# One main expert's work moves into the recurrence, and K's and V's front is cut into halves

## The chip, the cores and the metric

The kernel runs on one core of a Trainium2 chip. The metric is device microseconds of one execution. TensorE (PE) multiplies matrices into PSUM, VectorE (DVE), ScalarE (ACT) and GpSimd (POOL) work elementwise, SyncE (SP) issues most transfers. Each engine runs its own queue in order; semaphores tie the queues together.

## What is computed

Eight sequences of 256 tokens of width 128 go through two layers. Only the first one's parts matter here:

```python
xn = layernorm(x)
q, k = silu(causal_conv4(xn @ Wq)), silu(causal_conv4(xn @ Wk)); v = silu(causal_conv4(xn @ Wv))
beta = sigmoid(xn @ Wb)
# per chunk of 32 tokens and head (4 heads of 32):
A = strict_lower((k * beta) @ k.T);  Ainv = inverse(I + A)
u, w = Ainv @ (v * beta), Ainv @ (k * beta)
# recurrence over the 8 chunks of a sequence, all sequences and heads at once:
u_t = u_i - w_i @ S
o_i = q_i @ S + lower(q_i @ k_i.T) @ u_t
S   = S + k_i.T @ u_t
# statistics of short FIR(v), long FIR(v), o and v, together with xn, go into a gate MLP:
h1 = gelu(concat(xn, stats) @ W1 + b1)          # xn @ W1[:128] are the "token products"
# feed-forward: a main expert for every token, and two routed experts per sequence
main = gelu(xn @ W1m + b1m) @ W2m + b2m
probs = softmax(mean(xn) @ w_gate + b_gate);  top 2 of 8
x = x + mixture + alpha * main + (1 - alpha) * routed
```

A second layer (attention and a ternary linear map) follows.

## The kernel before, in words

The whole program is written by hand, one block per engine, with counted semaphores. Everything of the eight sequences (NB = 8) is held at once, 2048 tokens wide. PSUM is eight banks, PA (0 to 3) and PB (4 to 7).

*Front.* PE transposes the normalised tokens in four groups (L1604), ACT copies each to `xnT` (L1150), and K's projection runs group by group behind that (L1611), then Q's (`project`, L1616). For K, ACT waits for all four products and writes the newest convolution tap over the full width (`newest_tap`, L1155); DVE adds the three older taps (`convolve`, L1318); ACT applies Silu (L1161); PE transposes K to chunks (L1623); norms and the scaled K follow on DVE and ACT. The same two steps serve Q. For V, PE projects all four groups into PB (L1616 again), ACT copies them to `y0` (L1179), makes the four taps as products (L1181, L1184), and POOL adds them (L1049). Then PE forms the products for A in two halves of eight groups of chunks (L1665), ACT and DVE copy them out, PE transposes them so that each partition holds one inverse (L1672), and DVE scales them by beta (L1366).

In DVE's queue, ahead of L1366, stand `token_mean` (L1353) and `temperature_in` (L1357 to L1360), which the routing and the gate need later.

*Inverses and main experts.* DVE inverts all the 32x32 matrices at once by 31 steps of two instructions (L1374, L1376); its scratch `tmp` is `hT[:, 0]`. Beside it PE and ACT make the windows for the long FIR, its products, and then the main expert for the sequences 0 to 6 in turn (`main_up` L1711, GELU on ACT L1231, `main_down` L1728, `main_copy` L1222). When the inverses (`G_done`) and the main experts' GELUs are done, PE transposes the inverses (L1744), DVE copies them (L837), and PE forms U and W (L1764). Into that loop the main expert of the last sequence, number 7, is set by hand (`last_main_up` L1718, then `main_down(NB - 1)`).

*Recurrence.* Eight steps (n = 0 to 7). In each, PE forms w S (L1787) and q S (L1793), DVE subtracts from U (L1486), PE forms the state's increment (L1800) and the local output (L1808), DVE adds the increment to the state (L1498, in step 0 a copy, L1500) and writes the output (L1503). The next step's w S waits for the state. PE fills the end of steps 0 to 5 with token products of one chunk each (L1815, 256 columns, into bank 5), which ACT copies out (L892); the last two chunks are done together in step 7 (L1817, 512 columns). DVE sets statistics (L1404 to L1407) and the routing (`gate_logit` L1427 to L1430, `top_two` L1434 to L1438) between; POOL adds up other statistics in `tree_sum` (L1087) until step 3. The transposes of the statistics (L1833) and the gate follow.

Of the kernel before, what the change touches and what calls it, by code (L numbers as in the profile page):

```python
# [82 lines left out]
def attention_mix_kernel(nc, inp, out):  # L83
    ctx = ExitStack()
    with ctx:
# [711 lines left out]
        gate_x_piece = ps[:, 5, 0:NB * C]  # L797
        PIECES_INSIDE = NCH - 2
# [79 lines left out]
        def scalar_gates_and_experts(act):  # L878
# [23 lines left out]
            act.wait_ge(gate_x_in_ps, PIECES_INSIDE + 1)  # L902
            act.copy(xw[:, NB * C * PIECES_INSIDE:], ps[:, 5, :]).then_inc(gate_x_done, 1)
# [101 lines left out]
        def _(pool):  # L1005
# [40 lines left out]
            pool.wait_ge(newest_tap_done, 4)  # L1046
# [95 lines left out]
        def _(act):  # L1142
# [8 lines left out]
            act.wait_ge(proj_w_in, 64)  # L1151

            def newest_tap(projection, i, y, bank):
                act.wait_ge(proj_in_ps, projection + 1)
                act.activation(y[:].rearrange("p b l -> p (b l)"), flat(bank), ACT.Copy,  # L1155
                               scale=conv_w[:, i, TAPS - 1:TAPS]).then_inc(newest_tap_done, 1)

            newest_tap(0, 0, y0, PB)
            newest_tap(1, 2, y1, PA)
# [10 lines left out]
            act.wait_ge(proj_in_ps, 3)  # L1170
# [7 lines left out]
            act.wait_ge(proj_in_ps, 4)  # L1178
            act.copy(y0[:].rearrange("p b l -> p (b l)"), flat(PB)).then_inc(newest_tap_done, 1)  # L1179
            act.wait_ge(newest_tap_done, 3)  # L1180
# [38 lines left out]
            def main_copy(b):  # L1219

                act.wait_ge(main_y_in_ps, b + 1)
# [3 lines left out]
            for b in range(NB):  # L1225
                if b < NB - 1:
# [7 lines left out]
                if b:  # L1234
                    if b == 1:
                        act.wait_ge(log_temp_ready, 1)
                    main_copy(b - 1)
# [5 lines left out]
            for half in range(2):  # L1243
                act.wait_ge(main_up_in_ps, NB + half)
# [8 lines left out]
            main_copy(NB - 1)  # L1253
# [16 lines left out]
        def _(dve):  # L1270
# [43 lines left out]
            def convolve(n, i, y, bank):  # L1314
                dve.wait_ge(newest_tap_done, n + 1)
                p3 = flat(bank).rearrange("p (b l) -> p b l", b=NB)
# [6 lines left out]
                ins.then_inc(conv_done, 1)  # L1323

            convolve(0, 0, y0, PB)
            convolve(1, 2, y1, PA)

# [97 lines left out]
            def gate_logit():  # L1425
# [4 lines left out]
                dve.tensor_scalar(choice[:, 0:8], choice[:, 0:8], choice[:, 8:9], None, ALU.subtract).then_inc(choice_logits_done, 1)  # L1430

            def top_two():
# [3 lines left out]
                link(dve.tensor_scalar(choice[:, 0:8], choice[:, 0:8], choice[:, 8:9], None, ALU.mult))  # L1436
# [81 lines left out]
            for u in range(NB):  # L1518
                dve.wait_ge(gate_stats_in_ps, u + 1)
                if u == 0:  # L1520
                    dve.wait_ge(gate_x_done, PIECES_INSIDE + 1)
# [70 lines left out]
        def _(pe):  # L1592
# [19 lines left out]
            ins.then_inc(proj_in_ps, 1)  # L1612
# [39 lines left out]
            project(wqkv[:, 1, :], PB)  # L1652

            pe.wait_ge(chunks_done, 2)
            pe.wait_ge(silu_done, 2)
            for half, bank in enumerate((PA, PB)):
                if half:
                    pe.wait_ge(newest_tap_done, 3)
                for gg in range(NG // 2):
                    g = NG // 2 * half + gg  # L1660
# [61 lines left out]
            def main_down(b):  # L1722
                pe.wait_ge(main_up_done, b + 1)
                if b >= 4:
                    pe.wait_ge(main_y_done, b - 3)
# [5 lines left out]

            pe.wait_ge(long_tokens_done, 2)
            for b in range(NB):
                if b < NB - 1:
                    main_up(b)
                if b:
                    main_down(b - 1)

            pe.wait_ge(G_done, 1)
            pe.wait_ge(main_up_done, NB - 1)  # L1740
# [266 lines left out]
```

## Time and profile before

| | us |
|---|---|
| median of 3 runs | 442.12 |
| lowest and highest | 441.88, 443.01 |
| the profiled execution's own time | 442.68 |
| its span, first to last instruction | 440.9 |
| mean granted PE clock | 0.923 |

The span lies inside the time; 1.8 us are around it. In the profile, lines such as L1808 are lines of the kernel before, "PEld" is PE's loading of weights, and PEclk is the share of the full 2.4 GHz that was granted: 1.00, or 0.50, which is 1.2 GHz.

### The profile page before, as it was taken

To read this page: it belongs to the slowest core of one execution; us is meant where nothing else is said; L and a number is where in the kernel's file an instruction comes from. 1 tells how busy PE (TensorE), PEld (TensorE's weight loads), DVE (VectorE), ACT (ScalarE), POOL (GpSimd) and SP (SyncE) were. 2 spreads that over 40 slices of the span, in tenths; PEclk is the share of its full clock that TensorE was granted. 3 is DMA by queue.
4 is the path that set the end of the run, shared out by engine and by line. 5 is a ranking of instruction groups with operands and counts; after the bars stand their busy time and mean duration, and the time that the engine had idled before them with its cause. 6 is when DMAs were issued, how large, how long until landed. Compare 5 with 4: busy or idle time off the path is not lost.

```text
span 440.9 us, 11719 instructions
## 1 busy us (share of the span) xinstructions
PE 367.8 (83%) x4875; PEld 268.9 (61%) x4875; DVE 291.7 (66%) x510; ACT 250.6 (57%) x399; POOL 184.2 (42%) x209
## 2 busy tenths in 40 slices
PE   0925847677998897989699999977999999999994
PEld 0412546676988776842378887864566666656552
DVE  4497149999969788756586712177777777786311
ACT  1357497868578830236844843310777677676771
POOL 3920082891044695036033997643444524200100
PEclk9979967799999866866999999999899999999999
DMA  7980000004000000071204433222122222220000
GB/s 213 220 160 0 3 4 0 2 3 95 1 1 4 3 6 4 3 266 47 70 27 154 158 104 115 54 58 56 49 55 62 56 64 61 55 61 14 16 13 12
DMA packets 41345, 25.94 MB, mean 59 GB/s; under 512 B 20532, under 2 KB 38477, under 8 KB 41165
## 3 DMA queue, kind: packets, MB, share of 16 engines
q1 hardware_dynamic: 39013, 24.20, 20.3%
q10 hardware_dynamic: 2280, 0.99, 0.9%
q8 instruction: 38, 0.62, 0.6%
q14 instruction: 14, 0.11, 0.1%
HBM read 16.53 MB, written 1.05 MB: 40 GB/s over the span
## 4 chain that ended last, share of the span: by engine, by line
PE 65%; ACT 14%; DVE 12%; POOL 4%; issue 3%; DMA 2%; POOLq 0%; ACTq 0%; DVEq 0%
PE ps L575 7%; PE ps L548 7%; PE ps L1898 6%; PE ps L1881 5%; PE ps L563 5%; PE ps L1728 3%; PE ps L518 2%; PE ps L1808 2%; POOL arena L1049 2%; PE ps L1711 2%; PE ps L535 2%; DVE arena L1318 2%; PE ps L1864 1%; PE ps L1894 1%; PE ps L1695 1%
## 5 line engine op out<-in xcount | busy, mean ns | idle before, releaser
L690 DVE TENSOR_REDUCE arena<-ps 128x2 f32<-128x512 f32 x128 | 82.5, 685 | 24.8 <-PE ps L548 24.2
L629 ACT ACTIVATE arena<-ps 128x512 f32<-128x512 f32 x128 | 72.0, 600 | 25.3 <-PE ps L563 20.7
L548 PE MATMUL ps<-arena 96*128 96x256 bf16 x256 | 48.6, 276 | 3.7 <-DVE arena L690 3.6
L563 PE MATMUL ps<-arena 99*128 99x256 bf16 x256 | 47.9, 274 | 1.2 <-DMA arena<-arena 0.9
L575 PE MATMUL ps<-arena 128*9 128x256 f32 x512 | 33.7, 380 | 1.4 <-ACT arena L629 1.0
L548 PEld LDWEIGHTS ps<-arena 96*128 96x128 bf16 x256 | 20.7, 99 | 20.9 <-DVE arena L690 12.6
L563 PEld LDWEIGHTS ps<-arena 99*128 99x128 bf16 x256 | 24.0, 98 | 8.0 <-ACT arena L629 2.8
L1374 DVE TENSOR_TENSOR hT<-arena 128x62 f32<-128x62 f32 (+15 forms) x31 | 27.8, 898 | 1.1
L1118 POOL TENSOR_SCALAR arena<-arena,gall 128x512 f32<-128x512 f32 x10 | 18.6, 1862 | 19.8 <-DMA arena<-in_experts 19.8
L1376 DVE TENSOR_TENSOR arena<-arena,hT 128x62 f32<-128x62 f32 (+15 forms) x31 | 24.1, 777 | 1.1
L735 POOL TENSOR_SCALAR arena<-arena 128x32 bf16<-128x32 f32 x8 | 2.4, 301 | 49.4 <-DVE arena L690 49.4
L1087 POOL TENSOR_TENSOR arena<-arena 128x1024 f32<-128x1024 f32 (+4 forms) x20 | 20.3, 1014 | 3.6 <-ACT arena L1261 2.1
L1881 PE MATMUL ps<-xnT,arena 128*128 128x256 f32 x80 | 20.6, 380 | 0.2 <-ACT hT L927 0.2
L575 PEld LDWEIGHTS ps<-arena 128*9 128x9 f32 x512 | 10.9, 90 | 15.3 <-ACT arena L629 4.5
L1068 POOL TENSOR_TENSOR y<-y,arena 128x2040 f32<-128x2040 f32 (+1 forms) x2 | 8.6, 4324 | 25.1 <-DVE arena L1376 25.1
L1623 PE MATMUL ps<-ident,arena 128*128 128x128 f32 x64 | 11.2, 348 | 8.8 <-ACT arena L1161 7.8
L1728 PE MATMUL ps<-wm,arena 128*128 128x128 f32 x128 | 15.8, 277 | 3.0 <-ACT arena L1231 3.0
L927 ACT ACTIVATE arena<-ps,arena 128x256 f32<-128x256 f32 x24 | 10.1, 471 | 14.3 <-PE ps L1881 14.3
L1049 POOL TENSOR_TENSOR arena<-arena,X 128x2040 f32<-128x2040 f32 x1 | 4.5, 4519 | 32.0 <-ACT X L1184 32.0
L1728 PEld LDWEIGHTS ps<-wm,arena 128*128 128x128 f32 x128 | 15.3, 192 | 3.8 <-ACT arena L1231 3.4
L1623 PEld LDWEIGHTS ps<-ident,arena 128*128 128x128 f32 x64 | 10.0, 183 | 10.1 <-issue 10.0
L615 ACT COPY arena<-ps 128x256 f32<-128x256 f32 x32 | 11.9, 373 | 6.5 <-PE ps L575 5.8
(329 smaller groups left out, 906.1 us busy)
## 6 DMA issues: line engine op xcount, KB each, us to landing
arena<-arena SPq DMA_DIRECT2D x176, 32.0 KB
arena<-in_experts SPq DMA_DIRECT2D x10, 514.0 KB, 4.5
arena<-in_frev SPq DMA_DIRECT2D x16, 256.0 KB, 4.8
we<-in_experts SPq DMA_DIRECT2D x6, 514.0 KB, 4.5
X<-in_x SPq DMA_DIRECT2D x2, 512.0 KB, 5.1
arena<-arena SPq DMA_DIRECT2D x16, 64.0 KB, 2.0
y<-in_x SPq DMA_DIRECT2D x1, 1024.0 KB, 4.8
out_dram<-k_sl SPq DMA_DIRECT2D x8, 128.0 KB, 1.9
```

Of the source, the lines that this page charges most:

```text
L548: ins = pe.matmul(ps_first[:, u % 2, L * t:L * t + L], KT[0:PAD_ROWS, b % 3, h, P * t:P * t + P], QT[0:PAD_ROWS, b % 3, h, :], start=True, ...
L563: ins = pe.matmul(ps_scores[:, u % 3, L * t:L * t + L], KT[0:PAD_ROWS + MROWS, b % 3, h, P * t:P * t + P], QT[0:PAD_ROWS + MROWS, b % 3, h ...
L575: ins = pe.matmul(ps_out[32 * jj:32 * jj + DS + 1, :], V1[:, b % 5, t, head_of(4 * g + jj), :], E1[:, (4 * g + jj) % 8, t, :], start=(t == ...
L629: act.activation(E1[:, u % 8].rearrange("p t q -> p (t q)"), ps_scores[:, u % 3, :], ACT.Exp, scale=DS ** -0.5).then_inc(l1_exp_done, 1)
L690: dve.reduce_max(row_max[:, b % 2, :, h], ps_first[:, u % 2, :].rearrange("p (t k) -> p t k", t=2), axis=AX.X).then_inc(l1_max_done, 1)
L1087: pool.tensor_tensor(to, values[:, :, 0:w], values[:, :, w:2 * w], ALU.add).then_inc(trees_done, 1)
L1374: link(dve.tensor_tensor(t, bc(A_prob[:, s, :, w:].rearrange("p q c -> p c q"), 3, w), bc(G[:, s, :, 0:w], 1, m), ALU.mult))
L1376: ins = dve.tensor_tensor(G[:, w:, :, 0:w], G[:, w:, :, 0:w], t, ALU.subtract)
L1623: ins = pe.transpose(bank[:, g // 4, P * (g % 4):P * (g % 4) + P], chunk_tile(src, n, bh), ident[:])
L1728: ins = pe.matmul(PB[:, b % 4, D * t:D * t + D], main_h[:, b % 2, k, P * t:P * t + P], main_expert[:, HID + NBLK + P * k:HID + NBLK + P * ...
L1881: ins = pe.matmul(ffn_h[:, u % 2, L * (k % 2):L * (k % 2) + L], expert(b, e)[:, P * k:P * k + P], xnT[:, b, :], start=True, stop=True)
L1898: ins = pe.matmul(yt, hidden_of(b)[:, e, k, P * t:P * t + P], expert(b, e)[:, HID + NBLK + P * k:HID + NBLK + P * k + P], start=False, sto ...
```

## The change

K's newest tap is written in two halves (sequences 0 to 3 and 4 to 7), the first as soon as two of the four products are done, between the third and the fourth copy of `xnT`; DVE's older taps go by the same halves. V's projection is split: two groups ahead of the products for A, the other two after a quarter of these; `y0` is copied in halves.

The main expert of sequence 6 (LATE) leaves the row of main experts. In the recurrence, steps 0 and 1 each form half of its up part and steps 2 and 3 each half of its down part, in bank 5, with GELU and the copy on ACT in the steps' turn; its hidden values lie in `hT[:, 0]`. Sequence 7 (FILLER) stays in the U and W loop. The token products go to steps 4 to 7, two chunks (512 columns) each. Three waits (small weights, W's transposed copy, the masked local products) move from ahead of step 0 to behind its state product. The choice's Exp on ACT moves from step 1 to step 2. In `gate_logit` and `top_two`, one `tensor_scalar` each becomes a `tensor_tensor` with the per-row value broadcast. Semaphore counts follow.

```diff
-        gate_x_piece = ps[:, 5, 0:NB * C]
-        PIECES_INSIDE = NCH - 2
+        LATE, FILLER = NB - 2, NB - 1
+        main_piece = gate_x_piece = ps[:, 5, :]
+        late_h = hT[:, 0]
...
             for n in range(NCH):
-                if n == 1:
+                if n == 2:
                     act.wait_ge(choice_logits_done, 1)
...
-                if n < PIECES_INSIDE:
-                    act.wait_ge(gate_x_in_ps, n + 1)
-                    act.copy(xw[:, NB * C * n:NB * C * n + NB * C], gate_x_piece).then_inc(gate_x_done, 1)
+                if n < 2:
+                    act.wait_ge(main_up_in_ps, LATE + 3 + n)
+                    for k in (2 * n, 2 * n + 1):
+                        ins = act.activation(late_h[:, k, :], main_piece[:, L * (k % 2):L * (k % 2) + L],
+                                             ACT.Gelu_apprx_tanh, bias=main_expert[:, HID + k:HID + k + 1])
+                    ins.then_inc(main_up_done, 1)
+                if n == 3:
+                    act.wait_ge(main_y_in_ps, NB)
+                    act.activation(main_y[:, 2 * LATE:2 * LATE + 2, :].rearrange("p t d -> p (t d)"), main_piece[:, 0:2 * D],
+                                   ACT.Copy, scale=alph[:, 1:2]).then_inc(main_y_done, 1)
+                if 4 <= n < NCH - 1:
+                    act.wait_ge(gate_x_in_ps, n - 3)
+                    act.copy(xw[:, 512 * (n - 4):512 * (n - 4) + 512], gate_x_piece).then_inc(gate_x_done, 1)
...
-            newest_tap(0, 0, y0, PB)
-            newest_tap(1, 2, y1, PA)
+                if i >= 2:
+                    half = i - 2
+                    act.wait_ge(proj_w_in, 64)
+                    act.wait_ge(proj_in_ps, half + 1)
+                    act.activation(y0[:, 4 * half:4 * half + 4, :].rearrange("p b l -> p (b l)"), flat(PB[:, 2 * half:2 * half + 2, :]),
+                                   ACT.Copy, scale=conv_w[:, 0, TAPS - 1:TAPS]).then_inc(newest_tap_done, 1)
...
-            act.copy(y0[:].rearrange("p b l -> p (b l)"), flat(PB)).then_inc(newest_tap_done, 1)
+            for half in range(2):
+                act.wait_ge(proj_in_ps, 5 + half)
+                act.copy(y0[:, 4 * half:4 * half + 4, :].rearrange("p b l -> p (b l)"), flat(PB[:, 2 * half:2 * half + 2, :])).then_inc(newest_tap_done, 1)
...
-            for b in range(NB):
-                if b < NB - 1:
+            for b in range(LATE + 1):
+                if b < LATE:
                     act.wait_ge(main_up_in_ps, b + 1)
...
-            convolve(0, 0, y0, PB)
-            convolve(1, 2, y1, PA)
+            convolve(0, 0, y0, PB, slice(0, 4), False)
+            convolve(1, 0, y0, PB, slice(4, 8), True)
+            convolve(2, 2, y1, PA, slice(0, 8), True)
...
-                dve.tensor_scalar(choice[:, 0:8], choice[:, 0:8], choice[:, 8:9], None, ALU.subtract).then_inc(choice_logits_done, 1)
+                dve.tensor_tensor(choice[:, 0:8], choice[:, 0:8], choice[:, 8:9].broadcast_to([NB, NE]), ALU.subtract).then_inc(choice_logits_done, 1)
...
-                link(dve.tensor_scalar(choice[:, 0:8], choice[:, 0:8], choice[:, 8:9], None, ALU.mult))
+                link(dve.tensor_tensor(choice[:, 0:8], choice[:, 0:8], choice[:, 8:9].broadcast_to([NB, NE]), ALU.mult))
...
-            project(wqkv[:, 1, :], PB)
+            project_v(0)
+            project_v(1)
...
                 for gg in range(NG // 2):
+                    if gg == NG // 4 and not half:
+                        project_v(2)
+                        project_v(3)
...
+            def late_main_piece(r):
+                if r == 1:
+                    pe.wait_ge(main_up_done, LATE + 2)
+                if r < 2:
+                    for k in (2 * r, 2 * r + 1):
+                        ins = pe.matmul(main_piece[:, L * (k % 2):L * (k % 2) + L], main_expert[:, P * k:P * k + P],
+                                        xnT[:, LATE, :], start=True, stop=True)
+                    ins.then_inc(main_up_in_ps, 1)
+                else:
+                    t = r - 2
+                    pe.wait_ge(main_up_done, LATE + 3)
+                    for k in range(NBLK):
+                        ins = pe.matmul(main_piece[:, D * t:D * t + D], late_h[:, k, P * t:P * t + P],
+                                        main_expert[:, HID + NBLK + P * k:HID + NBLK + P * k + P], start=(k == 0), stop=(k == NBLK - 1))
+                    if t:
+                        ins.then_inc(main_y_in_ps, 1)
...
                 if g == NG // 2:
-                    main_down(NB - 1)
-                    pe.wait_ge(main_y_done, NB - 1)
+                    main_down(FILLER, LATE)
...
-            pe.wait_ge(WT_done, 2)
-            pe.wait_ge(local_masked, 1)
             for n in range(NCH):
...
+                if n == 0:
+                    pe.wait_ge(WT_done, 2)
+                    pe.wait_ge(local_masked, 1)
+                    pe.wait_ge(small_w_in, 16 * 17)
...
-                if n < PIECES_INSIDE:
-                    pe.matmul(gate_x_piece, w1x[:], xc[:, n], start=True, stop=True).then_inc(gate_x_in_ps, 1)
-                if n == NCH - 1:
-                    pe.matmul(ps[:, 5, :], w1x[:], xc[:, PIECES_INSIDE:NCH], start=True, stop=True).then_inc(gate_x_in_ps, 1)
+                if n < 4:
+                    late_main_piece(n)
+                else:
+                    j = n - 4
+                    if j:
+                        pe.wait_ge(gate_x_done, j)
+                    else:
+                        pe.wait_ge(main_y_done, NB)
+                    pe.matmul(gate_x_piece, w1x[:], xc[:, 2 * j:2 * j + 2], start=True, stop=True).then_inc(gate_x_in_ps, 1)
```

## Rows read from the trace of the kernel before

**Rows 1.** The page's part 4, shares of the chain that ended last

```profile
PE 65%; ACT 14%; DVE 12%; POOL 4%; issue 3%; DMA 2%; POOLq 0%; ACTq 0%; DVEq 0%
```

**Rows 2.** The chain in order of time, whole span: start us, us, what

```profile
20.46 1.98 ACT arena L1155
...
29.57 1.92 ACT arena L1161
...
50.98 1.88 ACT arena L1179
...
126.52 3.90 PE ps L1744 x128
```

**Rows 3.** Timeline 0 to 62: start us, us, instruction, [idle before]

```profile
16.12 1.91 PE L1611 MATMUL ps<-xnT,wqkv 128*128 128x512 f32 x2
...
18.59 0.59 ACT L1150 COPY xnT<-ps 128x512 f32<-128x512 f32 x1 [1.64 <-PE ps L1604]
...
22.46 7.07 DVE L1318 SCALAR_TENSOR_TENSOR arena<-ps,cw,arena 128x2040 f32<-128x2040 f32 x3 [6.08 <-ACT arena L1155]
...
25.81 1.28 ACT L1161 ACT_TABLE_LOAD   x1
...
47.19 3.70 PE L1616 MATMUL ps<-xnT,wqkv 128*128 128x512 f32 x8
...
55.25 1.49 PE L1665 MATMUL ps<-arena 32*32 32x64 f32 x128 [1.80 <-issue]
```

**Rows 4.** Timeline 62 to 130, inverses and main experts

```profile
65.39 3.76 POOL L1049 TENSOR_TENSOR arena<-arena,y 128x2024 f32<-128x2024 f32 x1
...
67.81 1.37 DVE L1359 TENSOR_TENSOR bcst<-bcst 128x16 f32<-128x16 f32 x1
...
69.30 2.28 DVE L1366 TENSOR_TENSOR arena<-ps,beta_p 128x2048 f32<-128x2048 f32 x1
...
122.64 3.87 PE L1728 MATMUL ps<-wm,arena 128*128 128x128 f32 x32
...
125.41 0.22 DVE L1376 TENSOR_TENSOR arena<-arena,hT 128x62 f32<-128x62 f32 x1
```

**Rows 5.** Timeline 126 to 160, up to the recurrence's second step

```profile
130.33 1.13 PE L1718 MATMUL ps<-xnT,wm 128*128 128x256 f32 x4
...
132.90 0.84 ACT L1246 ACTIVATE arena<-ps,wm 128x256 f32<-128x256 f32 x2
...
149.77 0.89 PE L1800 MATMUL ps<-arena,k_sl 32*32 32x32 f32 x62 [1.52 <-DVE arena L1473]
...
150.83 1.72 DVE L1500 COPY arena<-ps 32x256 f32<-32x256 f32 x4 [0.86 <-PE ps L1800]
...
152.82 1.91 ACT L882 ACTIVATE arena<-arena 128x2048 f32<-128x2048 f32 x1
...
158.36 1.22 PE L1815 MATMUL ps<-xnT,w1x 128*128 128x256 f32 x2
```

**Rows 6.** Timeline 160 to 197, recurrence

```profile
165.39 1.96 DVE L1436 TENSOR_SCALAR gw<-gw 8x8 f32<-8x8 f32 x1
...
188.39 2.08 PE L1817 MATMUL ps<-xnT,w1x 128*128 128x512 f32 x2
```

**Rows 7.** Two stretches of the recurrence: busy us by engine, PEclk, DMA

```profile
151.19:161.43 10.24, 10.23 (x245) 7.81 (x243) 7.22 (x20) 6.29 (x8) 9.53 (x10) 0.50 0.02 6
...
168.26:178.50 10.24, 8.05 (x227) 6.38 (x228) 7.26 (x22) 1.11 (x3) 3.71 (x11) 0.50 0.01 3
```

**Rows 8.** Steps 1, 4 and 6 of the recurrence, the same columns

```profile
153.46:159.51 6.05, 6.04 (x165) 4.82 (x164) 4.71 (x12) 3.33 (x5) 5.50 (x8) 0.50 0.03 8
...
170.45:176.30 5.85, 5.85 (x162) 4.67 (x162) 4.09 (x12) 0.42 (x1) 1.89 (x7) 0.50 0.02 6
...
180.83:184.76 3.93, 3.53 (x164) 3.06 (x163) 3.52 (x10) 0.71 (x2) 0.00 (x0) 1.00 0.01 4
```

**Rows 9.** Timeline of POOL, 165.0 to 167.2

```profile
164.96 2.37 POOL L1087 TENSOR_TENSOR arena<-arena 128x1024 f32<-128x1024 f32 x1
```

More of the change, by code:

```diff
@@ L1150, in _ @@
                 act.copy(xnT[:, 2 * i:2 * i + 2, :], PA[:, i, :]).then_inc(xnT_done, 1)
[L1151 to L1156, printed above, removed]
-            newest_tap(0, 0, y0, PB)
-            newest_tap(1, 2, y1, PA)
+                if i >= 2:
[4 more added lines that the diff above has]
+                                   ACT.Copy, scale=conv_w[:, 0, TAPS - 1:TAPS]).then_inc(newest_tap_done, 1)
+            act.wait_ge(proj_in_ps, 3)
+            act.activation(y1[:].rearrange("p b l -> p (b l)"), flat(PA), ACT.Copy,
+                           scale=conv_w[:, 2, TAPS - 1:TAPS]).then_inc(newest_tap_done, 1)
             act.wait_ge(conv_done, 1)
@@ L1243, in _ @@
             for half in range(2):
-                act.wait_ge(main_up_in_ps, NB + half)
+                act.wait_ge(main_up_in_ps, LATE + 1 + half)
                 for k in (2 * half, 2 * half + 1):
@@ L1312, in _, with convolve @@
                     normalise(dve, i - 1, DVE_TILES, xn_done)
-            def convolve(n, i, y, bank):
+            def convolve(n, i, y, bank, bs, done):
                 dve.wait_ge(newest_tap_done, n + 1)
-                p3 = flat(bank).rearrange("p (b l) -> p b l", b=NB)
+                p3 = flat(bank).rearrange("p (b l) -> p b l", b=NB)[:, bs]
+                y = y[:, bs]
                 for s in range(1, TAPS):
@@ L1520, in _ @@
                 if u == 0:
-                    dve.wait_ge(gate_x_done, PIECES_INSIDE + 1)
+                    dve.wait_ge(gate_x_done, 4)
                 if u >= 4:
@@ L1651, in _, with project_v @@
             pe.wait_ge(knT_done, 2)
-            project(wqkv[:, 1, :], PB)
+            def project_v(j):
+                ins = pe.matmul(PB[:, j, :], wqkv[:, 1, :], xnT[:, 2 * j:2 * j + 2, :], start=True, stop=True)
+                if j % 2:
+                    ins.then_inc(proj_in_ps, 1)
+            project_v(0)
+            project_v(1)
             pe.wait_ge(chunks_done, 2)
@@ L1720, in last_main_up, with main_down @@
                 ins.then_inc(main_up_in_ps, 1)
[L1722 to L1725, printed above, removed]
+            def main_down(b, place):
+                pe.wait_ge(main_up_done, place + 1)
+                if place >= 4:
+                    pe.wait_ge(main_y_done, place - 3)
                 for t in range(2):
@@ L1730, in main_down @@
                 ins.then_inc(main_y_in_ps, 1)
+            def late_main_piece(r):
[14 more added lines that the diff above has]
+                        ins.then_inc(main_y_in_ps, 1)
             pe.wait_ge(long_tokens_done, 2)
-            for b in range(NB):
-                if b < NB - 1:
+            for b in range(LATE + 1):
+                if b < LATE:
                     main_up(b)
                 if b:
-                    main_down(b - 1)
+                    main_down(b - 1, b - 1)
             pe.wait_ge(G_done, 1)
-            pe.wait_ge(main_up_done, NB - 1)
+            pe.wait_ge(main_up_done, LATE)
             for c in range(C):
@@ L1747, in _ @@
                     ins.then_inc(GT_in_ps, 1)
-            pe.wait_ge(main_y_done, NB - 2)
+            pe.wait_ge(main_y_done, LATE)
             last_main_up(0)
```

34 lines of the change are left out of this document (16 added, 18 removed).

## The prediction

> **What bounds the kernel now.** I read the page's chain of work first [rows 1]: TensorE (PE) carries 65% of it, ScalarE (ACT) 14%, VectorE (DVE) 12%. Then the chain in order of time [rows 2], to see where it leaves PE: in the first 55 us it runs over ACT and DVE, from K's newest tap (20.46) to K's Silu (29.57) and, later, over V's copy into y0 (50.98) and GpSimd's (POOL's) V convolution. Then the timeline of three stretches [rows 3 to 6]: the front, the inverses with the main experts beside them, and the recurrence. Last the clock and the length of the recurrence's steps [rows 7, 8].
>
> Two things are to be seen. First, the inverses on DVE (71.6 to 125.63) and the main experts on PE (end 126.51) finish 0.9 us apart [rows 4]; the transposes of G (L1744) start at 126.52 [rows 2], when both are done. Shortening one alone is worth at most that 0.9. Second, the recurrence is not a PE stage of one speed: a step at granted clock 0.50 (1.2 GHz) took 5.85 us with PE busy throughout, one at 1.00 (2.4 GHz) took 3.93 with PE busy 3.53 [rows 8].
>
> **K's front, part by part.** K's first two products end at 18.03 [rows 3], so the first half tap, half of 1.98 [rows 2], runs 18.1 to 19.1. The fourth xnT copy, which began at 18.59 [rows 3], is queued behind it on ACT and begins at 19.1, so it, the last K product and all of Q come 0.5 later. DVE's taps are 7.07 for three over the whole [rows 3]; two halves cost that plus some 0.3 of fixed cost, so 19.1 + 7.4 + waits = 26.8 instead of 29.53. That is 2.7 saved, but ACT must first do Q's tap and load Silu's table, which ended at 27.09 [rows 3] and comes 0.5 later: 27.6. Silu starts there instead of at 29.57: **1.95 saved**, and everything behind it up to the V projection moves as one.
>
> **V in two halves.** Eight V instructions took 3.70 [rows 3]. Now four of them (1.95), then half of the first A bank (128 instructions; the row at 55.25 has 128 in 1.49), then the other four (1.85): V is complete 5.3 after its start instead of 3.7. The second half's copy needs only half of the 1.88 [rows 2], so y0 is ready at 6.25 against 5.67: **0.55 given back**. ACT's V products, and POOL's three adds behind them, move by -1.4 net. PE's A products gain: they start 1.7 earlier against V, and as they stand in "issue" gaps like the 1.80 [rows 3], I let their end move by that 1.7 as well.
>
> **Start of the inverses.** DVE's L1359, a small sum with both inputs in SBUF, began at 67.81 and ended at 69.18, just after POOL's third add (65.39 + 3.76 = 69.15) [rows 4]: it stood behind POOL's instruction. L1366 is queued behind it and the inverses behind that. New arrival of L1359: 67.81 - 1.95 - 1.7 = 64.15; new start of the third add: 65.39 - 1.4 = 64.0. A near tie. If L1359 loses, as 0.15 says, the inverses start 1.4 earlier; if it wins, L1366 runs beside the add and the gain grows by something between 0 and 3.5, of which I take 1.9, since ACT's copies of A stay behind its V products. In the sum: lost, -1.4, so G is done at 124.2.
>
> **One main expert less.** One expert's two halves leave PE's stretch: the down part is half of 3.87 [rows 4], the up part twice 1.13 less pipeline fill, 1.8 [rows 5]. PE ends at 126.51 - 3.7 - 1.4 = 121.4 and then waits for G. The transposes start at 124.3 instead of 126.5: **2.2 saved**, no more, because DVE's inverses are what is late next. Between there and the recurrence nothing is removed; GELU's table is ready earlier on ACT, but DVE's queue of sums sets that stage's end. The wait of main_y_done that goes from the U, W loop had long been met; at nothing. PE's new 2.8 us of idleness may cost clock: before 149.77 it had been idle 1.52 [rows 5], and from 151.19 the clock was 0.50 [rows 7]. The L1744 transposes took 3.90 at 1.00 [rows 2], so the price is 0 to 3.9; I carry 0 in the sum and this in the range.
>
> **Recurrence, start.** The wait for W's transposed copies moves behind the first state products: PE idled 1.52 there and DVE's first state copy 0.86 [rows 5]. Saved: **0.9**.
>
> **Recurrence, products.** Steps 0 to 5 had a 256-column product (1.22 at half clock), step 6 none, step 7 one of 512 columns, 2.08 at half clock [rows 5, 6]. Now steps 0 to 3 have half an up or half a down part (1.13 for the up part by L1718, about 1.0 once PE is full) and steps 4 to 7 a 512-column one. So a full-clock step is 3.53 + 1.0 = 4.5 and a half-clock step 5.85 + 2.08 - 1.22 = 6.7 [rows 5, 6, 8]; the six steps from 153.46 to 184.76 averaged 5.2 [rows 8].
>
> Work is added to every step, so the clock decides. The two half-clock stretches of [rows 7] began after PE had idled: before 149.77, and behind L1436's 1.96 at 165.39 [rows 6]. The change shortens the first pause and fills part of the second, and step 6, the one without a product, gets one. So I expect mostly full clock. The Trainium skill (TensorE: Matmul & The Clock Gate, Part 1) says the same: the throttled state is the default, and activity releases it.
>
> A new wait: step 1's main piece waits for step 0's GELU, which stands on ACT behind L882 (ends 154.73), a table load of 1.28 and a pair of activations of 0.84 [rows 3, 5]: 156.85 on the old clock of this stage. Queued behind that piece is step 2's first product, on which DVE waits. Counted from the stage's old times, step 1 starts at 151.95 instead of 153.46 (0.9 from above, 0.6 from clock), step 2 at 157.9, step 3 adds 5.9 (its DVE stall remains in part), the four others 4.5 each. Step 7 starts at 181.8 against 184.76: **3.0 saved** at full clock; each half-clock step gives back 2.2. I take half a step: 1.0 back, **2.0 saved**. Step 7 and its statistics are set by DVE; unchanged.
>
> **The two routing instructions.** L1430 and L1436 become sums with both inputs in SBUF. L1436's 1.96 ended with POOL's instruction (164.96 + 2.37) [rows 6, 9], as L1359's 1.37 did [rows 4], and L1359 is of the new kind. So I count nothing; the bounds are 0 and the whole 1.96. The Trainium skill (SBUF — State Buffer, Who interferes with whom) has the rule: a VectorE instruction with two SBUF inputs contends with a GpSimd instruction that reads SBUF. By it this edit saves 0, without it up to 1.96; L1359's row agrees.
>
> **Sum.** -2.2 (transposes) - 2.0 (recurrence) = -4.2 on a span of 440.9, whose execution took 442.68: 438.5. That execution lies 0.56 above the median of 442.12, so the median comes to **437.9**.
>
> **Rivals.**
> 1. *The clock keeps its old pattern* (two steps of six at half): -2.2 - 3.0 + 2 x 2.2 = -0.8, 441.3. For it: the 32-wide products that fill most of a step stay as they are. Against: twice the wide product in each step.
> 2. *Slower: half clock through most of the recurrence.* The doubled products run at 1.2 GHz and every step becomes PE's, 6.7. The point is 2.4 half-clock steps of six; with four, +3.6, 445.7. What could do it: the wait for GELU in step 1 idles PE as L1436 did, and the clock falls there.
> 3. *L1359 slips ahead of POOL's third add and the clock stays full*: -4.1 - 3.0 = -7.1, 435.0; if the routing instructions are freed too, 433.0. For it: a margin of 0.15.
> 4. *The front does nothing for the end*: GELU, or the transposes at half clock after the idle 2.8, take back the 2.2: -2.0 + up to 1.7, 440 to 442. It lies within the ranges above.
>
> **How the numbers follow.** Chances: forecast 0.48 (own range 435.5 to 440.0), rival 3 0.20, rivals 1 and 4 together 0.20, rival 2 0.12. A difference under 0.3% (1.3 us) can't be told from no change here. Below 440.8 lie the forecast, rival 3 and under half of rivals 1 and 4: 0.75. Within: 0.13. Above 443.4: 0.12. The range 432.5 to 443.0 leaves out the far end of rival 3 and most of rival 2.
>
> **What would show it.** K's Silu at about 27.6; y0's second copy ending near 51.5; L1359 ending together with POOL's third add; L1744 starting near 124.3 with PE idle before it; the first state products before W's transposed copy ends; the steps' lengths, 4.5 at clock 1.00 and 6.7 at 0.50, and fewer than two of them at 0.50; L1430 or L1436 still ending with a POOL sum. The prediction is wrong if the transposes don't move by 2, or if three steps or more run at half clock.

## The result, and the profile after

The changed kernel is slower: 449.93 us (448.14 to 451.47, four executions) against 442.56 (441.88 to 444.50, four) for the kernel before, ratio 1.0171, 95% interval 1.0124 to 1.0217. In a later series twelve executions of it gave 445.56 (441.47 to 451.75) against 443.19 of 35, ratio 1.0043 (0.9997 to 1.009). So by the ratios it loses 0.4 to 1.7%; the second interval just reaches no change, and the first four executions were on the slow side of its spread. The forecast of 437.9 and its range, to 443.0, miss both medians; the sign is wrong too. Medians below are over all executions, while ratios leave out those more than 1.5% above the fastest of their kernel (16 of 31 of the kernel before beside e1 to e4, none of e6 and e7), so the two can differ.

The profiled execution took 451.47, its span is 449.7 (before 440.9). The page's part 4, the shares of the chain that ended last, answers to [rows 1]: TensorE's share stays near where it was, VectorE's goes from 12% to 22%, since the inverses now stand in the chain in place of ACT's passes (14% to 8%) and the main experts.

```profile
PE 62%; DVE 22%; ACT 8%; issue 4%; POOL 2%; DMA 2%; ACTq 0%; POOLq 0%; DVEq 0%
```

The chain in order of time (start us, us, what) answers to [rows 2]: first K's tap and Silu, then the transposes of G, then the start of the recurrence, which is to be read slowly.

```profile
17.75 1.11 ACT arena L1166
...
27.26 1.92 ACT arena L1172
...
125.69 5.52 PE ps L1787 x128
...
152.21 1.80 ACT arena L882
154.00 1.80 ACT arena L883
155.80 0.02 issue
155.82 1.28 ACT L894
157.10 0.01 issue
157.12 0.84 ACT hT L894 x2
157.95 0.32 ACT arena L910
158.27 0.02 issue
158.29 0.42 DVE arena L1422
158.71 0.31 DVE arena L1513
```

From 152.21 to 158.7 the chain never touches PE. ACT does two long passes, L882 (a square) and L883 (an absolute value), loads GELU's table, does the GELU pair of the moved expert, and only then the squares of step 0 (L910). DVE sums those squares (L1422) and has its state update (L1513) queued behind the sum; PE's second step needs the state.

The timeline of the front (start us, us, instruction, idle before) answers to [rows 3] and the first half of [rows 4]:

```profile
41.30 3.57 PE L1652 MATMUL ps<-ident,k_sl 128*128 128x128 f32 x16 [3.72 <-DVE k_sl L1347]
...
46.48 1.98 PE L1670 MATMUL ps<-xnT,wqkv 128*128 128x512 f32 x4
...
51.83 1.01 ACT L1191 COPY arena<-ps 128x1024 f32<-128x1024 f32 x1 [2.25 <-PE ps L1670]
...
65.39 3.75 POOL L1060 TENSOR_TENSOR arena<-arena,y 128x2024 f32<-128x2024 f32 x1
...
66.33 2.84 DVE L1374 TENSOR_TENSOR bcst<-bcst 128x16 f32<-128x16 f32 x1
...
69.29 2.28 DVE L1381 TENSOR_TENSOR arena<-ps,beta_p 128x2048 f32<-128x2048 f32 x1
...
71.60 0.22 DVE L1389 TENSOR_TENSOR hT<-arena 128x62 f32<-128x62 f32 x1
```

K's Silu came 2.3 us earlier than before, and the inverses start at 71.60 as before. POOL's third add starts at the same 65.39, and L1374 (L1359 of before), 1.5 earlier at its start, ends with that add (65.39 + 3.75 = 69.14, 66.33 + 2.84 = 69.17).

The same view from the end of the inverses to step 3 of the recurrence answers to [rows 4 to 6]:

```profile
125.69 5.50 PE L1787 MATMUL ps<-ident,arena 64*64 64x64 f32 x128 [2.28 <-DVE arena L1391]
...
149.53 0.75 PE L1839 MATMUL ps<-arena,k_sl 32*32 32x32 f32 x64 [0.21 <-ACT arena L1273]
...
158.01 2.07 PE L1763 MATMUL ps<-xnT,wm 128*128 128x256 f32 x4 [1.61 <-ACT hT L894]
158.29 0.42 DVE L1422 TENSOR_REDUCE arena<-arena 128x8 f32<-128x256 f32 x1 [2.90 <-ACT arena L910]
...
168.93 0.81 DVE L1451 TENSOR_TENSOR gw<-gw 8x8 f32<-8x8 f32 x1
```

The row to see is the fourth: DVE idles 2.90 us for ACT's squares. PE's second piece of the moved expert idles 1.61 for the GELU.

Steps of the recurrence and the half-clock stretch (length, busy us of PE, PEld, DVE, ACT, POOL, then granted clock, DMA share, GB/s), which answer to [rows 7, 8]: step 1, step 2, step 6, and the stretch.

```profile
153.15:160.38 7.23, 5.20 (x168) 3.92 (x167) 3.57 (x13) 5.34 (x7) 6.61 (x9) 0.78 0.03 7
160.38:167.08 6.70, 6.70 (x169) 5.91 (x169) 3.89 (x10) 2.79 (x6) 6.23 (x7) 0.50 0.01 2
...
185.00:189.54 4.54, 4.43 (x166) 3.33 (x165) 3.40 (x9) 1.13 (x3) 0.00 (x0) 1.00 0.01 4
157.26:181.16 23.90, 22.86 (x518) 18.32 (x522) 14.39 (x41) 5.39 (x13) 14.88 (x22) 0.50 0.01 3
```

The six steps from 153.15 to 189.54 took 36.39; before, 31.30 [rows 8]. That is 5.1 of the 8.8 us by which the span grew. Of the rest 3.0 lies behind 221 us, in parts that the change doesn't touch, where PE's mean clock was 0.98 and before 0.99; the spread between executions (last section) is wider than that.

### The profile page after: what moved, and what is told of

Its sections match the earlier page's. It is cut to its first block, busy times and chain, and to the rows that moved or that the text cites. A ratio compares the mean times of both kernels' runs of the same rounds, so it can differ in the third digit from the quotient of the medians.

```text
span 449.7 us, 11707 instructions
## 1 busy us (share of the span) xinstructions
PE 377.5 (84%) x4869; PEld 275.5 (61%) x4869; DVE 291.6 (65%) x513; ACT 251.7 (56%) x399; POOL 183.4 (41%) x209
## 3 DMA queue, kind: packets, MB, share of 16 engines
q1 hardware_dynamic: 39013, 24.20, 20.5%
## 4 chain that ended last, share of the span: by engine, by line
PE 62%; DVE 22%; ACT 8%; issue 4%; POOL 2%; DMA 2%; ACTq 0%; POOLq 0%; DVEq 0%
PE ps L575 7%; PE ps L548 7%; DVE arena L1391 6%; PE ps L1944 6%; PE ps L1927 6%; DVE hT L1389 5%; PE ps L563 5%; PE ps L518 2%; PE ps L535 2%; PE ps L1806 2%; PE ps L1851 2%; PE ps L1910 2%; PE ps L1690 1%; PE ps L1940 1%; PE ps L1639 1%
## 5 line engine op out<-in xcount | busy, mean ns | idle before, releaser
L1391 DVE TENSOR_TENSOR arena<-arena,hT 128x62 f32<-128x62 f32 (+15 forms) x31 | 27.9, 899 | 1.1
L1129 POOL TENSOR_SCALAR arena<-arena,gall 128x512 f32<-128x512 f32 x10 | 17.3, 1733 | 22.0 <-DMA arena<-in_experts 22.0
L1389 DVE TENSOR_TENSOR hT<-arena 128x62 f32<-128x62 f32 (+15 forms) x31 | 24.1, 777 | 1.1
L1639 PE MATMUL ps<-ident,arena 128*128 128x128 f32 x64 | 12.9, 385 | 7.6 <-ACT arena L1172 5.4
L1639 PEld LDWEIGHTS ps<-ident,arena 128*128 128x128 f32 x64 | 11.6, 204 | 9.0 <-issue 8.8
L1927 PE MATMUL ps<-xnT,we 128*128 128x256 f32 x48 | 13.9, 424 | 2.6 <-ACT hT L938 2.1
L682 DVE TENSOR_TENSOR k_sl<-ps,k_sl 128x256 f32<-128x256 f32 x8 | 3.4, 425 | 18.7 <-PE ps L537 18.7
```

The lines of the kernel that those rows point to most:

```text
L1129: pool.tensor_scalar(w2, w2, gates_all[:, i:i + 1], None, ALU.mult).then_inc(expert_scaled, 1)
L1389: link(dve.tensor_tensor(t, bc(A_prob[:, s, :, w:].rearrange("p q c -> p c q"), 3, w), bc(G[:, s, :, 0:w], 1, m), ALU.mult))
L1391: ins = dve.tensor_tensor(G[:, w:, :, 0:w], G[:, w:, :, 0:w], t, ALU.subtract)
L1639: ins = pe.transpose(bank[:, g // 4, P * (g % 4):P * (g % 4) + P], chunk_tile(src, n, bh), ident[:])
L1927: ins = pe.matmul(ffn_h[:, u % 2, L * (k % 2):L * (k % 2) + L], expert(b, e)[:, P * k:P * k + P], xnT[:, b, :], start=True, stop=True)
```

## The experiments

The table has the median and range of each, the kernel before in the same series, the ratio with its interval, and from each run's profile the start of the transposes of G, step 1 of the recurrence, and the six steps from step 1 to step 7. A profile is of one execution; for e3, e5, e6, e9 and e10 it is the fastest of the run.

| run | us, n | before | ratio | transposes | step 1 | six steps |
|---|---|---|---|---|---|---|
| before (first series) | 442.56, 4 | | | 126.5 | 6.05 | 31.3 |
| after (first series) | 449.93 (448.14–451.47), 4 | 442.56 | 1.0171 [1.0124, 1.0217] | 125.7 | 7.23 | 36.4 |
| e1_front | 443.31 (441.30–452.13), 10 | 443.83 | 1.0056 [0.9973, 1.0138] | 126.8 | 5.52 | 26.8 |
| e2_rec | 446.01 (442.52–452.96), 10 | 443.83 | 1.0094 [1.0034, 1.0154] | 125.0 | 7.23 | 33.9 |
| e3_no_late | 443.26 (438.14–447.24), 10 | 443.83 | 0.9964 [0.9914, 1.0015] | 123.3 | 5.37 | 31.7 |
| e4_tokens_first | 443.07 (438.97–446.50), 10 | 443.83 | 0.9974 [0.9921, 1.0028] | 125.1 | 5.56 | 30.5 |
| after_again | 445.56 (441.47–451.75), 12 | 443.19 | 1.0043 [0.9997, 1.009] | 125.3 | 7.23 | 34.6 |
| e5_squares_later | 446.71 (441.09–453.68), 12 | 443.19 | 1.0076 [1.0026, 1.0125] | 125.3 | 5.91 | 30.9 |
| e6_early_sums | 446.03 (444.18–449.70), 12 | 443.19 | 1.0096 [1.0055, 1.0137] | 123.1 | 7.23 | 34.6 |
| e7_both | 439.77 (437.25–443.20), 12 | 443.19 | 0.9952 [0.991, 0.9994] | 123.8 | 5.58 | 29.9 |
| e8_early_alone | 444.59 (438.28–449.34), 12 | 443.03 | 0.9973 [0.9923, 1.0024] | 130.6 | 6.57 | 30.9 |
| e9_no_halves | 440.78 (438.33–447.36), 12 | 443.03 | 0.9955 [0.9921, 0.9988] | 123.1 | 5.57 | 28.6 |
| e10_expert_back | 442.56 (439.30–449.11), 12 | 443.03 | 1.001 [0.9973, 1.0047] | 126.7 | 5.34 | 28.0 |

**Which part is slow: e1 and e2.** e1 is the kernel before with only K's and V's halves; e2 is the changed kernel without them. The lines that differ:

```
 e1:  +    if i >= 2: ...  y0[:, 4 * half:4 * half + 4, :] ...
      +    convolve(0, 0, y0, PB, slice(0, 4), False)
      +    project_v(0); project_v(1) ... project_v(2); project_v(3)
 e2:  the other lines of the diff, with K and V as before
```

> The kernel before with the front's halves alone (K's tap and taps in halves, V in two parts around the A products); main experts and recurrence as before. Theory 1 (the loss arises in the recurrence, from DVE waiting for ACT's squares behind GELU, and the clock that falls then): no loss here, 442 +- 1, since y0 is complete at about 52.8 as before and the inverses start near 71.6. Theory 2 (the front itself costs, by PE pauses that now fall so that the clock drops in the K transposes, and by V's give-back): 2 to 4 slower, 444.5 to 446.5, inverses starting later than 71.6. My prediction's own step (inverses 1.4 earlier) would show 70.2 and a time of 441 to 442, PE's main experts ending at 125.1.

> The changed kernel with the front of before: sequence 6's main expert in steps 0 to 3, double token products in 4 to 7, moved waits, the two routing sums. Theory 1: all of the loss is here, 448 to 451, with DVE idle near 3 us in step 1 before the squares' sum and three or four steps of 6.7 at clock 0.50. Theory 2: only about half of it, 445 to 447.

The loss is in e2, so in the moved expert and the recurrence, though its 446.01 lies in the 445 to 447 of theory 2 (half of the loss) and not in the 448 to 451 of theory 1. The halves alone can't be told from no change. A line of e1 says why, the first products after K's normalisation, beside the same products of e2 (each the timeline of its own kernel):

```profile
41.65 3.29 PE L1641 MATMUL ps<-ident,k_sl 128*128 128x128 f32 x16 [3.45 <-DVE k_sl L1336]
```

```profile
43.03 1.97 PE L1647 MATMUL ps<-ident,k_sl 128*128 128x128 f32 x16 [3.30 <-DVE k_sl L1343]
```

With the halves these 16 transposes start 1.4 to 2 earlier and take 3.3 instead of 1.97, as the granted clock is 0.50 there. In all nine executions profiled with the halves a half-clock stretch of 3.4 to 10.2 us lay over them; without the halves in one of four (e8). So V's projection began at 45.98 to 46.87 in the nine with the halves, and at 46.15, 46.61 and 47.19 in the three without them that had full clock there (e9, e2, before). What makes the clock fall there was not tried.

e1 also shows the old products at full clock in five steps, which the kernel before didn't: step 2, and steps 2 to 6 together, columns as above.

```profile
158.79:162.58 3.79, 3.70 (x162) 2.97 (x162) 3.41 (x10) 0.42 (x1) 3.62 (x3) 1.00 0.02 4
158.79:180.07 21.28, 18.72 (x811) 15.26 (x811) 18.08 (x54) 3.44 (x9) 12.35 (x18) 1.00 0.02 5
```

**What in the recurrence: e3 and e4.** e3 leaves sequence 6's main expert out (its rows of the output lack that expert; a zero fill stands in). e4 has the whole computation, with the token products in steps 0, 1, 6 and 7 and the main expert in steps 2 to 5, so that no GELU stands ahead of step 0's squares; the choice's Exp on ACT goes back to step 1 with it.

```
 e3:  -    if n < 2: act.wait_ge(main_up_in_ps, LATE + 3 + n) ... Gelu ...
      -    if n < 4: late_main_piece(n)
 e4:  -    if n < 4: late_main_piece(n)
      +    if 2 <= n < 6: late_main_piece(n - 2)
      ...
      -    if n == 2: ... choice ... Exp ...
      +    if n == 1: ... choice ... Exp ...
      -    if n < 2: act.wait_ge(main_up_in_ps, LATE + 3 + n)
      +    if n in (2, 3): act.wait_ge(main_up_in_ps, LATE + 1 + n)
```

> The changed kernel without sequence 6's main expert at all (its part of the output is left out): steps 0 to 3 have no product, ACT no GELU and no table load there; all else as changed. Theory 1: ACT's squares of step 0 come right behind its two wide activations, DVE's idle in step 1 is under 1 us, and steps 0 to 3 take 4 to 5.9 each: 436 to 442 in all. A rival (the clock, not the wait, sets the steps, and without wide products it stays at 0.50 longer): steps 1 to 4 at 0.50 take 4.7 to 5 each and the time lies at 441 to 445. If the loss lay ahead of the recurrence (transposes at half clock, front), the time would be 444 or more.

> The changed kernel with another order of the same products: token products in steps 0, 1, 6 and 7, the main expert in steps 2 to 5, Exp of the choice on ACT back in step 1. No GELU and no GELU table load stands ahead of step 0's squares on ACT. Theory 1: DVE's 2.9 us of idleness in step 1 shrinks below 1.5, PE does not pause there, fewer steps run at 0.50, and 3 to 7 us come back: 443 to 447. Rival (the doubled products alone cost, whatever their order, because PE sets every step): within 1.5 of the changed kernel, 448.5 to 451.

Step 1 falls from 7.23 to 5.37 and 5.56. But e3's clock was at 0.50 for most of its six steps, without any GELU in them and with DVE idle only 0.82 for the squares:

```profile
153.24:173.72 20.48, 19.23 (x595) 15.54 (x597) 14.28 (x43) 3.64 (x7) 14.70 (x22) 0.50 0.02 4
```

So a long half-clock stretch doesn't need the GELU. e3's 443.26 lies where its rival (the clock sets the steps) put it, above the 436 to 442 of theory 1.

e4's timeline shows the new order on ACT; the idle of DVE's sum (the last line) is 1.23 where it was 2.90, and PE's piece waits for nothing:

```profile
153.95 0.44 ACT L911 ACTIVATE arena<-arena 128x256 f32<-128x256 f32 x1
...
154.12 1.13 PE L1866 MATMUL ps<-xnT,w1x 128*128 128x512 f32 x2
154.40 1.28 ACT L889 ACT_TABLE_LOAD   x1
154.42 0.42 DVE L1423 TENSOR_REDUCE arena<-arena 128x8 f32<-128x256 f32 x1 [1.23 <-ACT arena L911]
```

e4 does the same products as the changed kernel at a median that is no longer above that of before. What separates the two is the order in the queues, the Exp's place included.

**The changed kernel again, and the two places where the GELU is waited for: after_again and e5.** after_again is the changed kernel unaltered. e5 sums step 0's squares together with step 1's, so that DVE doesn't wait for ACT in step 0; PE's second piece still waits for the GELU.

```
 e5:  +    if n == 0: return
      ...
      +    first = 0 if n == 1 else n
      -    heads(delta_sq[:, BH * n:BH * n + BH, :])
      +    heads(delta_sq[:, BH * first:BH * n + BH, :])
```

> The changed kernel itself once more, beside the others of this job, since single executions of one kernel have spread over some 13 us with the granted clock. Theory 1 (recurrence: ACT's squares behind GELU, then half clock): it stays slower than the kernel before in the mean by 3 to 6, and by 3 to 6 at an equal mean clock too; step 1 takes 7.2 again, whatever the clock. If the first four times were only an unlucky draw of clocks, its mean lies within 1.5 of the kernel before.

> The changed kernel, but DVE sums step 0's squares together with step 1's, one step later, so nothing in step 1 waits for ACT's first squares; GELU stays where it is, and PE's second piece still waits for it. Theory 1: DVE's idle of 2.9 goes and the new state is done before PE's piece; step 1 shrinks from 7.2 to 6 to 6.6 (PE's wait for GELU remains), and 1 to 3 of the loss come back. Rival A (DVE's wait is all of it): 4 to 6 come back, as in the run with the token products first. Rival B (PE's wait for GELU is all of it): step 1 still takes 7.0 or more.

after_again's median is 2.4 above that of before, less than the 3 to 6 expected. In its profile step 1 ran at clock 0.99 and still took 7.23, so this length is a wait, not the clock; step 5 is shown below it.

```profile
151.92:159.15 7.23, 4.25 (x167) 3.42 (x167) 3.57 (x13) 5.92 (x8) 6.60 (x9) 0.99 0.02 7
...
174.51:181.51 7.00, 5.64 (x164) 3.48 (x163) 3.62 (x10) 0.90 (x2) 0.00 (x0) 0.85 0.02 5
```

The waits of that step 1, from its timeline: the GELU pair, PE's piece behind it, DVE's sum, and step 2's first product.

```profile
155.88 0.84 ACT L894 ACTIVATE hT<-ps,wm 128x256 f32<-128x256 f32 x2
...
156.78 1.13 PE L1763 MATMUL ps<-xnT,wm 128*128 128x256 f32 x4 [1.61 <-ACT hT L894]
157.06 0.42 DVE L1422 TENSOR_REDUCE arena<-arena 128x8 f32<-128x256 f32 x1 [2.89 <-ACT arena L910]
...
159.15 1.08 PE L1826 MATMUL ps<-arena 128*32 128x128 f32 x16 [1.24 <-DVE arena L1513]
```

In e5's timeline DVE's state update runs without idle, and what ends step 1 is PE's wait:

```profile
153.98 1.70 DVE L1517 TENSOR_TENSOR arena<-arena,ps 32x256 f32<-32x256 f32 x4
...
156.66 1.13 PE L1767 MATMUL ps<-xnT,wm 128*128 128x256 f32 x4 [1.61 <-ACT hT L894]
```

So of the 1.67 by which step 1 is longer than in e4, DVE's wait is 1.32 (7.23 to 5.91) and PE's the other 0.35. In time, though, e5 gained nothing, where 1 to 3 were expected back: 446.71 against 445.56 in the same series. Its profile is of its fastest execution (441.09), so it can't say where the others lost it. That stays open; removing DVE's wait alone is not shown to pay.

**The late start of the inverses: e6 and e7.** L1374 belongs to `temperature_in`, which stands with `token_mean` ahead of the inverses in DVE's queue, and it meets POOL's add. Here the two functions go into DVE's pause ahead of the copies of A; e6 does that to the changed kernel, e7 to e4.

```
      +    token_mean()
      +    temperature_in()
           for half, bank in enumerate((PA, PB)):
               dve.wait_ge(A_in_ps, half + 1)
           ...
      -    token_mean()
      -    temperature_in()
           dve.wait_ge(A_problems_in_ps, 1)
```

> The changed kernel, but DVE's token mean and the small routing sums go into the pause ahead of A's copies, so none of them stands between the copies of A and the scaling by beta, and none meets POOL's V adds. If the small sum behind POOL's third add holds the inverses, they start 1.7 to 2.4 earlier (69.2 to 69.9 where 71.6 was) and the time falls by 1 to 2.5 against the changed kernel. Rival (A's transposes or ACT's copies hold them): under 0.7 earlier, no difference in time.

> Token products in steps 0, 1, 6 and 7 and the main expert in 2 to 5, together with the early token mean and routing sums. If both reasons hold they add: 5 to 8 under the changed kernel and 1 to 4 under the kernel before, near 440 in the mean. If the early inverses only lengthen PE's pause ahead of U and W, or the clock takes the gain, it is level with the kernel before.

It works on the wait: in e7 the scaling of A starts under POOL's add, and not behind it.

```profile
65.78 3.76 POOL L1061 TENSOR_TENSOR arena<-arena,y 128x2024 f32<-128x2024 f32 x1
...
67.58 2.29 DVE L1383 TENSOR_TENSOR arena<-ps,beta_p 128x2048 f32<-128x2048 f32 x1 [3.82 <-PE ps L1699]
```

It removes a wait that the changed kernel doesn't always have. In after_again, e3, e4 and e5 L1374 slipped in just ahead of the add:

```profile
66.79 0.25 DVE L1374 TENSOR_TENSOR bcst<-bcst 128x16 f32<-128x16 f32 x1
...
67.08 3.78 POOL L1060 TENSOR_TENSOR arena<-arena,y 128x2024 f32<-128x2024 f32 x1
```

Where L1374 does meet the add, the edit is worth some 2: e10 has V's projection at 46.77 and the inverses at 69.81, e1 has them at 46.81 and 71.94.

With the GELU ahead (e6) the time stays that of the changed kernel, 446.03 with step 1 at 7.23, where 1 to 2.5 less was expected, though the transposes begin 2.2 earlier than in after_again (whose half-clock stretch over K's transposes was 10.2 long, e6's 3.4). With e4's order (e7) it is 439.77, faster than the kernel before. e6 and e7 differ in the order of the pieces (with the Exp's place) alone, in one series on one chip: 6.3 us between the medians. This is the clearest row on the cause.

How the order costs that is only in part the wait. The six steps are 4.7 longer in e6's profile than in e7's. Step 1 has 1.65 of it. Step 3 has 1.06: its routing instruction L1452 began at 163.25 during an add of POOL and took 1.27, while in e7 the same instruction (L1453, 161.58) took 0.20. Steps 5 and 6 have 2.0: the clock fell to 0.50 at 177.0 in e6 and stayed at 1.00 there in e7. Whether the order brings the last two about in every execution was not tried.

**Which parts carry e7: e8, e9, e10.** e8 is the kernel before with the early sums alone, e9 is e7 without the halves, e10 is e7 with the main expert and the token products back where they were.

```
 e8:  before + the edit of e6
 e9:  e7 - K and V in halves
 e10: before + halves + later wait for W's transposed copies + the edit of e6
```

> The kernel before, with only the two small sums (token mean and temperature) moved ahead of VectorE's copies of A, into its pause there. Theory one (the inverses and the main experts end within 1 us of each other, so freeing the inverses alone leaves TensorE late): the inverses start near 69.5 instead of 71.6, the transposes of G still start near 126 behind the main experts, and the time is that of the kernel before within 1 us, 442.5 to 444. Rival (the moved sums alone are what made the version with both edits fast): 440 to 441, with the transposes 2 us earlier.

> The version with the token products in steps 0, 1, 6 and 7, the main expert of sequence 6 in steps 2 to 5 and the early sums, but K's and V's front of the kernel before. Theory one (the halves gain nothing at the inverses): the time of the version with the halves, 439 to 441, step 1 of the recurrence 5.6 and no GELU wait in it. Rival (the halves carry part of the gain once the expert no longer stands in the way): 441.5 to 443, with the inverses starting 1 to 2 us later than 69.5.

> K and V in halves, the early sums and the later wait for the transposed W, but all main experts ahead of the inverses' end and the token products as in the kernel before: the version with both edits, without the move of the main expert. Theory one (moving the expert pays when its GELU does not stand ahead of the squares, as it takes 1.7 to 3 us off the wait for the transposes and gives back less): 442 to 443.5, the transposes starting near 126 behind TensorE's experts. Rival (each piece moved into the recurrence costs there what it saves ahead of it; steps at full clock are 3.8 to 4.0 with the old products and 4.2 to 4.7 with the new): 439 to 440.5, as fast as the version with the expert moved or faster.

In e8's profile the clock was at 0.50 from 42.45 to 52.69, and all its rows up to the recurrence stand some 4 us late. The early sums alone do nothing that can be told (e8), the halves aren't needed (e9), and without the moved expert no gain can be told (e10). The transposes' rows in e10 and e9, each from its own timeline, say what is late:

```profile
122.94 3.88 PE L1743 MATMUL ps<-wm,arena 128*128 128x128 f32 x32
...
126.74 3.95 PE L1759 MATMUL ps<-ident,arena 64*64 64x64 f32 x128
```

```profile
123.14 3.95 PE L1775 MATMUL ps<-ident,arena 64*64 64x64 f32 x128 [1.18 <-DVE arena L1389]
```

In e10 PE goes from its last main expert to the transposes without idle at 126.74; in e9 it waits 1.18 for DVE and starts 3.6 earlier. So in these runs the early sums pay only with the expert moved and e4's order. That the moved expert in e4's order needs the early sums is not shown: e4's interval (0.9921 to 1.0028) overlaps nearly all of e7's (0.9910 to 0.9994). The price in the recurrence: six steps in e9, then in e10,

```profile
149.44:178.01 28.57, 25.50 (x994) 20.67 (x993) 21.94 (x66) 10.81 (x19) 18.71 (x26) 1.00 0.02 5
```

```profile
152.23:180.23 28.00, 24.56 (x976) 19.61 (x976) 22.14 (x66) 8.53 (x16) 18.73 (x26) 0.90 0.02 5
```

0.6 longer, at a higher clock; at equal clock it is more (1.7 over five steps, against e1, below). e7 and e9 both beat before and after; between the two the runs don't tell.

## Why the prediction was wrong, by its own steps

**K's front.** Silu at 27.6 was forecast, 27.26 measured. That this moves everything up to V's projection by 1.95 failed: 46.48 against 47.19, 0.7 earlier, because K's transposes ran at 0.50 (3.57 for 1.97, 1.6 of the 2.3 that Silu had gained). The taps in halves took 7.70 (18.89 to 26.59) where 7.4 was forecast. I had priced the clock behind the inverses and in the recurrence, and not at all in the front.

**V in halves.** From V's start to y0's second copy 6.25 was forecast; 46.48 to 52.84 is 6.36. Held. But with V only 0.7 earlier, the forecast 51.5 became 52.84, where it stood before, and POOL's adds with it.

**Start of the inverses.** L1374 ending together with POOL's third add was forecast and held in the first profile; the 1.4 was not there, since the add itself came no earlier. L1374 came 1.5 earlier, at 66.33, where 64.15 was forecast. The near tie was real: in four later profiles L1374 won it, which is rival 3's condition. In e3 the inverses then began 2.5 earlier (69.12). In after_again, e4 and e5, where V stood late (POOL's third add at 67.08 in after_again), they began only 0.4 to 0.5 earlier (71.06 to 71.23); L1381 waited 1.66 for A's transposes there. The Trainium skill (SBUF — State Buffer, Who interferes with whom) has a two-input VectorE instruction contend with a GpSimd instruction that reads SBUF; the trace agrees, L1374 growing from 1.37 to 2.84 as it met the add earlier.

**Transposes.** 124.3 and 2.2 saved were forecast; 125.69 and 0.8 measured, with PE idle 2.28 (2.8 forecast). In this execution the transposes then took 5.50 instead of 3.95, within the 0 to 3.9 that I had kept in the range and left out of the sum; in after_again, e2 and the others shown they took 3.95. e6 starts them at 123.1, and its profile keeps that lead up to step 7 (183.87, after_again's 186.52), but its median is no lower; where its other executions lose it is not shown.

**Recurrence, start.** 0.9 was forecast. From the transposes to step 1 it took 26.5 in e1 and 25.5 in e10, which has the later wait: 1.0, and PE's idle there is 1.56 in e1 and 0.21 in e10. So it held in these rows, though over the nine profiles with the later wait and full clock in the transposes the stretch took 25.4 to 26.6. In the first profile (125.69 to 153.15, 27.5) the half clock of the transposes hides it.

**Length of a step.** 4.5 at full and 6.7 at half clock were forecast; 4.54 and 6.70 measured. Held. What failed is the 3.0 that I made of them. The new steps were set against six old steps at mean clock 0.71 (18.2 of their 31.3 us at 0.50 by [rows 7, 8], more than rival 1's "two steps of six"), so the sum credited the change with a clock that the old products get just as well: in e1 five of them took 21.28 at 1.00, in e9 the corresponding five of the new (155.01 to 178.01) 23.00. At equal clock the doubled products (in e9's order) cost some 0.3 a step. No gain was in this term.

**The new wait.** This is the step of the prediction that failed where the sign turned: with the GELU ahead of the squares (after, e2, e5, e6) the medians lie above the kernel before, without it (e4, e7, e9) they don't. I saw that PE's piece would wait for the GELU and said in the same paragraph what is queued behind it on PE. I didn't ask what is queued behind it on ACT. after_again happens to let the terms be compared, as its step 1 starts at 151.92 where 151.95 stood in this sum (on the old times, without the 2.2): the GELU pair ended at 156.72 (forecast 156.85) and PE's piece at 157.9 (forecast 157.9 for step 2's start). Step 2 started at 159.15. The missing 1.25 is the way from the GELU over L910 and L1422 to L1513. That this wait alone turned the sign is not shown, as e5 removed it and stayed at 446.71.

**The clock in the recurrence.** Half a step at 0.50 was forecast; the first profile had three whole steps and the end of step 1 at it, from the pause in step 1 on (157.26). All four profiles with the GELU ahead in which DVE waits for the squares (after, after_again, e2, e6) have a half-clock stretch beginning between 156.5 and 159.0, of 3.4 to 23.9 us. That was rival 2, with its place named and a chance of 0.12. Its cause, PE idle for the GELU, is not shown: in e5 PE idled the same 1.61 and the clock stayed at 1.00 until 176.1, and without the GELU ahead stretches began at 153.2 in e3 (20.5 us) and at 154.9 in e7 (3.4). That rival 2's 445.7 lies between the two series' medians is luck, as it counted four half-clock steps and after_again's profile has two stretches of 3.4. The mean length of a stretch, and how long the stretches of the other first executions were, was not settled.

**Routing instructions.** Nothing was counted. In the 13 profiles the two instructions took 0.15 to 0.23 in 14 of 26 cases. In the other 12 they took 0.30 to 1.96, and each of these had begun during an add of POOL and ended within 0.03 us of that add's end: L1436 [rows 6], L1451 here at 169.74 where POOL's add ended at 169.71, the same in after_again after 1.38. Both forms are among the 12, the old with up to 1.96 and the new with up to 1.38.

**Chances.** 0.75 on faster was too much: the sum rested on two terms (2.2 and 2.0) that both assumed a favourable clock. The half clock over K's transposes took most of the first, the wait in step 1 and the half clock behind it the second. Both signs of being wrong that the prediction named came: the transposes moved by 0.8 and not 2, and three steps ran at half clock.

## What to carry to other kernels

When an activation with a table load of its own is put into a gap, list what stands behind it in that engine's queue, and who waits for that: here one pair of GELUs ahead of a small square cost 1.7 us in a step, and the same work two steps later kept no engine waiting so (e7 against e6: 6.3 us less in all, of which the wait is one part). Price new work against old work at the same granted clock, or the forecast takes the luck of one trace for a gain. Where two engines finish within 1 us of each other, price both: freeing the inverses alone (e8, e10) and moving the expert alone (e4) can't be told from nothing, the two together (e7, e9) measured 0.5%.

## What the runs showed of the hardware

Executions of one kernel on one core differ by more than was assumed: 438.45 to 449.62 in 35 of the kernel before, and they follow the mean granted clock, 438.45 us at 0.937 and 446.45 at 0.916, some 2.7 us for each 0.01 by a straight line through the 35. The Trainium skill (TensorE: Matmul & The Clock Gate, Part 1) says that the number of slow matmuls at a kernel's start varies from run to run; the traces show the like in the middle of this one, as one kernel's half-clock stretch in the recurrence began at 157.26 in one execution and at 159.00 in another, and lasted 23.9 and 3.4 us. One profile of such a kernel shows mechanisms, not its time: e5's was of an execution 5.6 us below its own median.

PE also stopped for nothing that the profile shows, inside a run of equal small products; step 5 of after_again has such a row, and e1 has one of 0.86 at the same products. Behind after_again's the clock fell to 0.50 at 179.5; e7 paused 1.12 there and kept 1.00.

```profile
178.97 0.60 PE L1851 MATMUL ps<-arena 32*32 32x32 f32 x19 [1.17 <-issue]
```
